# Joining the end of one graph layer with the node stage of the next: layer 2 to layer 3 of a four-layer graph network

## The chip, the cores and the metric

The kernel runs on one core of a Trainium2 chip. The metric is the device time of one execution in microseconds. The engines are TensorE (PE), VectorE (DVE), ScalarE (ACT), GpSimd (POOL) and SyncE (SP, which issues transfers). Every engine runs its own list of instructions in order and waits on semaphores that others count up.

## The reference, cut to what matters

There are 6,250 nodes with 256 features and 100,000 edges, sorted by destination. Four layers add to `x`, each from `h = relu(layernorm(x))`. The change lies between layers 2 and 3, both attention layers:

```
# layer 2: one softmax over all edges and self loops, 4 heads
h = (relu(layernorm(x)) @ W2).reshape(n, 4, 64)
scores = sum(leaky(h[src]) * a_src) + sum(leaky(h[dst]) * a_dst)
w = softmax(scores, axis=0)
x = x + segment_sum(h[src] * w, dst) + b2
# layer 3: a softmax per destination, 8 heads
h = (relu(layernorm(x)) @ W3).reshape(n, 8, 32)
a_src, a_dst = sum(h * att_src, -1), sum(h * att_dst, -1)
alpha = softmax per destination of leaky(a_src[src] + a_dst[dst])
x = x + relu(segment_sum(h[src] * alpha, dst) + b3)
```

## The kernel before, in words

Nodes lie in `NT` = 49 tiles of 128 partitions; `x`, and the sums `agg` (256 features, 8 heads' denominators, 8 maxima), stay in SBUF. A layer is a node stage (`nodes`), an edge stage that gathers rows of a table in HBM and adds them into `agg`, and an end that adds the result to `x`. Stages are blocks, with a barrier of all engines between them. Inside a block the order on each engine is written out by hand, with semaphores between engines; no scheduler moves anything.

`nodes(2)` and `nodes(3)` first take the statistics of all 49 tiles on DVE (`bn_stats`, L517), then the mean, the variance, ACT's square root (L466) and DVE's `rstd` and `shift` (L527, L528). A pipeline over tiles with two buffers of everything follows: ACT normalizes a tile (L473), PE transposes it (L588), ACT copies that (L479), PE multiplies by the weights (L597), ACT takes the product into `row` (L503), DVE computes the scores out of the row (L563 in layer 2 alone, L565, L566, and small copies L570 to L573), SP stores features and source scores into `head_table` (L443). ACT takes a product only once the store from the same `row` buffer, two tiles earlier, has landed.

`attention_edges(2)` leaves sums over edges with local maxima. `finish_global` turns them into the softmax over everything. A head of small DVE instructions works on 392 elements (L1352 to L1371): exponents on ACT, the maximum over partitions on POOL (L1389), the total by a product on PE (L1402). It gives `m`, the factor of every node's sum, and `own`, the factor of the node's own features. Meanwhile SP loads all old features back from `head_table` (L1343), and the bias behind them (L1344). Then DVE makes five passes over 12,544 elements per partition: `agg` times `m` (L1380), `h` times `own` (L1381), their sum (L1382), the bias (L1383), the sum into `x` (L1384). After the barrier comes `nodes(3)`. `attention_edges(3)` begins with a memset on POOL (L954), its gathers (L963) and small memsets on DVE.

Of the kernel before, what the change touches and what calls it, by code (L numbers as in the profile page):

```python
# [65 lines left out]


def freed(eng, sem, value):

    if not isinstance(value, int) or value > 0:  # L70
        eng.wait_ge(sem, value)
# [43 lines left out]
def flat(ap):  # L115
    return ap.rearrange("a b -> (a b)")
# [209 lines left out]
def nodes(nc, t, ins, layer):  # L326
# [4 lines left out]
    attention = layer >= 2  # L331
    pairs = R // 2 if layer == 1 else 0
    ctx = ExitStack()
    with ctx:
# [8 lines left out]
        weight = {0: "L0_gnn_weight", 1: "L1_gnn_weight", 2: "L2_gnn_W", 3: "L3_gnn_W"}[layer]  # L343
# [19 lines left out]
        if attention:  # L363
            heads = 4 if layer == 2 else H
# [9 lines left out]
        n_weights = {0: 1, 1: 2, 2: 3, 3: 3}[layer]  # L374
# [36 lines left out]
        with nc.Block() as block:  # L411
            @block.sync
            def _(sp):
                if layer == 1:
                    for c in range(2):
                        sp.dma_start(w[:, c, :].rearrange("p (r o) -> p r o", r=R),
                                     ins[weight][:, c * P:(c + 1) * P, :].rearrange("r p o -> p r o")).then_inc(weights_in, 16)
                    with nc.allow_non_contiguous_dma(reason="small gate weights"):
                        for c in range(2):
                            sp.dma_start(gate_w[:, c, :], ins["L1_gnn_gate_weight"][:, c * P:(c + 1) * P, 0].rearrange("r p -> p r")).then_inc(weights_in, 16)  # L420
                else:
                    src = ins[weight] if layer != 3 else ins[weight].rearrange("f h d -> f (h d)")
                    sp.dma_start(w[:, :, :], src.rearrange("(c p) o -> p c o", p=P)).then_inc(weights_in, 16)
# [5 lines left out]
                if layer == 3:  # L429
                    for k, n in enumerate(("L3_gnn_att_src", "L3_gnn_att_dst")):  # L430
                        sp.dma_start(att[:, k, :], flat(ins[n]).partition_broadcast(P)).then_inc(weights_in, 16)
# [76 lines left out]
            def _(dve):  # L508
# [31 lines left out]
                def finish(it, par):  # L540
# [8 lines left out]
                    if attention:  # L549
                        dve.wait_ge(taken[par], it + 1)  # L550
                        feats = row[:, par, 0:F]
                        base = 5 if layer == 2 else 3
                        k0 = (it * 2 + par) * base + n_links
# [8 lines left out]
                        if layer == 2:  # L562
                            step(nc.vector.scalar_tensor_tensor(act_h[:, :], feats, 0.2, feats, ALU.mult, ALU.max))  # L563
                            feats = act_h[:, :]
# [6 lines left out]
                        if layer == 2:  # L571
                            nc.vector.tensor_copy(t["src_score"][:, here, :].rearrange("p a (h r) -> p (a h) r", r=rep), dup[0]).then_inc(chain, 1)
# [4 lines left out]
                if attention:  # L577
                    dve.wait_ge(chain, n_links + NT * (5 if layer == 2 else 3))
# [743 lines left out]
def finish_global(nc, t, ins):  # L1322


    ctx = ExitStack()
    with ctx:
        def sb(n, shape, dt=F32):
            return ctx.enter_context(nc.sbuf_tensor("f2_" + n, shape, dt))

        sem = ctx.enter_context(semaphores(nc, "f2_"))  # L1330

        h = sb("h", [P, NT, F])
        bias = sb("bias", [P, F])
        m, own, q, top, low = (sb(n, [P, NT, H]) for n in ("m", "own", "q", "top", "low"))
        best, best_all, part, inv = (sb(n, [P, H]) for n in ("best", "best_all", "part", "inv"))
        pz = ctx.enter_context(nc.psum_tensor("f2_pz", [P, 512], F32))
        h_in, bias_in, chain, best_ready, all_ready, exp_in, exp_out, part_ready, z_ready = (
            sem(n) for n in ("h_in", "bias_in", "chain", "best_ready", "all_ready", "exp_in", "exp_out", "part_ready", "z_ready"))
        everywhere = [P, NT, H]
        with nc.Block() as block:  # L1340
            @block.sync
            def _(sp):
                sp.dma_start(h[:, :, :], t["head_table"].rearrange("(t p) f -> p t f", p=P)[:, :, 0:F]).then_inc(h_in, 16)  # L1343
                sp.dma_start(bias[:, :], ins["L2_gnn_b"].partition_broadcast(P)).then_inc(bias_in, 16)  # L1344

            @block.vector
            def _(dve):
                link = Chain(dve, chain)
                agg, x = t["agg"], t["x"]
                den, tail = agg[:, :, F:F + H], agg[:, :, F + H:W]  # L1350

# [4 lines left out]
                nc.vector.tensor_tensor(own[:, :, :], t["src_score"][:, :, :], top[:, :, :], ALU.subtract).then_inc(exp_in, 1)  # L1356
                link(nc.vector.tensor_tensor(q[:, :, :], top[:, :, :], t["dst_score"][:, :, :], ALU.add))
                link(nc.vector.tensor_tensor(q[:, :, :], q[:, :, :], t["valid"][:, :].rearrange("p (t h) -> p t h", h=H), ALU.add))
                nc.vector.tensor_reduce(best[:, :], q[:, :, :].rearrange("p t h -> p h t"), AX.X, ALU.max).then_inc(best_ready, 1)
                dve.wait_ge(all_ready, 1)  # L1360
                nc.vector.tensor_tensor(q[:, :, :], q[:, :, :], best_all[:, :].unsqueeze(1).to_broadcast(everywhere), ALU.subtract).then_inc(exp_in, 1)
                dve.wait_ge(exp_out, 3)
# [3 lines left out]
                nc.vector.reduce_sum(part[:, :], low[:, :, :].rearrange("p t h -> p h t"), AX.X).then_inc(part_ready, 1)  # L1366
                dve.wait_ge(z_ready, 1)
# [3 lines left out]
                link(nc.vector.tensor_tensor(own[:, :, :], own[:, :, :], q[:, :, :], ALU.mult))  # L1371

                def by_head(x_):
                    return x_.rearrange("p t (h c) -> p t h c", h=H)

                heads = [P, NT, H, C]
                feats = agg[:, :, 0:F]
                dve.wait_ge(h_in, 16)
                dve.wait_ge(bias_in, 16)
                link(nc.vector.tensor_tensor(by_head(feats), by_head(feats), m[:, :, :].unsqueeze(3).to_broadcast(heads), ALU.mult))  # L1380
                link(nc.vector.tensor_tensor(by_head(h[:, :, :]), by_head(h[:, :, :]), own[:, :, :].unsqueeze(3).to_broadcast(heads), ALU.mult))  # L1381
                link(nc.vector.tensor_tensor(h[:, :, :], h[:, :, :], feats, ALU.add))  # L1382
                link(nc.vector.tensor_tensor(h[:, :, :], h[:, :, :], bias[:, :].unsqueeze(1).to_broadcast([P, NT, F]), ALU.add))  # L1383
                link(nc.vector.tensor_tensor(x[:, :, :], x[:, :, :], h[:, :, :], ALU.add))  # L1384

            @block.gpsimd
            def _(pool):
                pool.wait_ge(best_ready, 1)
                nc.gpsimd.partition_all_reduce(best_all[:, :], best[:, :], P, RMAX).then_inc(all_ready, 1)  # L1389

            @block.scalar
            def _(act):
                act.wait_ge(exp_in, 1)
                nc.scalar.activation(m[:, :, :], m[:, :, :], ACT.Exp).then_inc(exp_out, 1)
                nc.scalar.activation(own[:, :, :], own[:, :, :], ACT.Exp).then_inc(exp_out, 1)
                act.wait_ge(exp_in, 2)
                nc.scalar.activation(q[:, :, :], q[:, :, :], ACT.Exp).then_inc(exp_out, 1)

            @block.tensor
            def _(pe):  # L1400
                pe.wait_ge(part_ready, 1)
                nc.tensor.matmul(pz[:, 0:H], t["ones"][:, :], part[:, :], start=True, stop=True).then_inc(z_ready, 1)  # L1402
# [38 lines left out]
def program(nc, ins, out):  # L1441
    ctx = ExitStack()
    with ctx:
        def sb(name, shape, dt=F32):
            return ctx.enter_context(nc.sbuf_tensor(name, shape, dt))
# [33 lines left out]
        finish_global(nc, t, ins)  # L1479
        nodes(nc, t, ins, 3)  # L1480
# [23 lines left out]
```

## Time and profile before

| what | us |
|---|---|
| median of three runs (6362.42 to 6369.39) | 6363.52 |
| the profiled execution's own time | 6360.82 |
| its span, from the first to the last instruction | 6359.0 |
| DVE busy in the span | 3951.9 (62%) |
| PE busy | 4158.8 (65%) |
| POOL busy | 3773.2 (59%) |
| ACT busy | 2031.7 (32%) |
| mean granted TensorE clock (1 is 2.4 GHz) | 0.748 |

The busy shares are means over about a dozen stages, each with another limit, so they do not tell what one stage costs. Times in the sections below are microseconds from the span's start. A row of the order of time names the start, the duration, the engine, the line of the kernel, the operation and the operands, and in brackets how long the engine stood idle before it and what ended that.

### The profile page before, as it was taken

What the parts mean: (1) busy time and instruction counts of PE and PEld (TensorE: products, weight loads), DVE (VectorE), ACT (ScalarE), POOL (GpSimd) and SP (SyncE); (2) the same over time, 40 slices, a digit from 0 to 9 for tenths busy, and PEclk for the clock granted to TensorE, in tenths of its full rate; (3) what the DMA queues carried; (4) which work ended last, traced back from release to release, by engine and by line L of the source; (5) the groups of instructions that cost most, each with busy time, mean ns of one, the idle gap of its engine ahead of it and who ended that gap; (6) DMA issues with size and microseconds to landing.
All of it is one profiled execution on the core that took longest, in us unless ns stands there. A gap on an engine that the chain in (4) does not pass through costs nothing. (4 is left out here: it accounts for less than half of the span.)

```text
span 6359.0 us, 88176 instructions
## 1 busy us (share of the span) xinstructions
PE 4158.8 (65%) x13609; PEld 2650.1 (42%) x13610; DVE 3951.9 (62%) x13629; ACT 2031.7 (32%) x5887; POOL 3773.2 (59%) x3386
## 2 busy tenths in 40 slices
PE   1645454555509999789888854666666257777774
PEld 0544444444404444333333333444444135555553
DVE  2444444444452222466666677888888879999998
ACT  0322222222202222100000024555555157666663
POOL 2488888888820000377777724777777027777773
PEclk9877777777759999855555567787888587777777
DMA  5767676766673444333333322444444135555553
GB/s 188 167 103 106 103 106 103 106 105 103 103 210 132 145 145 145 124 101 101 101 101 101 101 59 86 112 111 111 111 112 111 54 96 161 157 156 157 161 156 113
DMA packets 492510, 766.84 MB, mean 121 GB/s; under 512 B 69206, under 2 KB 383980, under 8 KB 492262
## 3 DMA queue, kind: packets, MB, share of 16 engines
q0 software_dynamic: 240736, 445.53, 33.1%
q1 hardware_dynamic: 251606, 319.83, 15.6%
q14 instruction: 155, 1.27, 0.1%
q8 instruction: 13, 0.21, 0.0%
HBM read 505.58 MB, written 265.39 MB: 121 GB/s over the span
## 5 line engine op out<-in xcount | busy, mean ns | idle before, releaser
L963 POOL DMA_INDIRECT a_rows<-head_table,a_index x1664 | 1596.7, 960 | 544.9 <-issue 379.3
L732 POOL DMA_INDIRECT sums<-e_sums,e_index x832 | 1309.7, 1574 | 420.4 <-DMA sums<-e_sums,e_index 170.8
L801 POOL DMA_INDIRECT e_rows<-msg_table,e_index x832 | 828.9, 996 | 1088.5 <-DVE e_index L812 836.2
L1286 PE MATMUL a_psum<-a_rows,a_S 128*128 128x272 f32 (+1 forms) x3328 | 1195.9, 518 | 78.1 <-DVE agg L1181 75.9
L864 PE MATMUL e_psum<-e_rows,e_S 128*128 128x256 f32 x1664 | 948.2, 680 | 148.9 <-DMA e_rows<-msg_table,e_index 98.2
L1286 PEld LDWEIGHTS a_psum<-a_rows,a_S 128*128 128x128 f32 x3328 | 806.5, 258 | 290.9 <-DVE agg L1181 122.8
L694 PE MATMUL e_psm<-e_M,e_S 128*128 128x128 f32 x1664 | 384.3, 424 | 758.9 <-DVE e_unused L671 758.9
L1181 DVE TENSOR_TENSOR agg<-agg,a_psum 128x128 f32 (+2 forms) x3328 | 801.1, 284 | 98.8 <-PE a_psum L1286 66.1
L864 PEld LDWEIGHTS e_psum<-e_rows,e_S 128*128 128x128 f32 x1664 | 402.0, 298 | 695.1 <-DMA e_rows<-msg_table,e_index 348.6
L694 PEld LDWEIGHTS e_psm<-e_M,e_S 128*128 128x128 f32 x1664 | 357.0, 326 | 799.4 <-issue 773.1
L608 PE MATMUL n_pm<-agg,n_hT 128*128 128x512 f32 x1568 | 687.3, 596 | 0.0
L843 DVE TENSOR_TENSOR agg<-agg,e_psum 128x128 f32 x1664 | 381.8, 283 | 281.3 <-PE e_psum L864 276.6
L681 DVE TENSOR_TENSOR e_index<-e_off,e_stage 128x8 int32<-128x8 f32 x104 | 17.9, 172 | 835.0 <-DMA sums<-e_sums,e_index 835.0
L991 ACT ACTIVATE a_S<-col_no,a_stage 128x128 f32<-128x128 f32 x1664 | 508.0, 388 | 0.1
L1160 DVE TENSOR_TENSOR a_rows<-a_rows,a_bank_top 128x2048 f32<-128x2048 f32 x208 | 471.8, 2268 | 0.0
L608 PEld LDWEIGHTS n_pm<-agg,n_hT 128*128 128x128 f32 x1568 | 295.2, 191 | 353.0 <-issue 353.0
L466 ACT ACT_TABLE_LOAD x3 | 3.8, 1283 | 1371.0 <-DVE n_var L525 1371.0
L547 DVE TENSOR_TENSOR n_msg<-n_pm,n_gate 128x512 f32<-128x512 f32 x196 | 135.5, 691 | 492.9 <-PE n_pm L608 492.9
L700 PE MATMUL e_psum<-agg,e_SM 128*128 x1664 | 430.1, 417 | 0.1
L713 ACT COPY e_SM<-e_psm 128x512 f32<-128x512 f32 x208 | 121.7, 585 | 925.1 <-PE e_psm L694 925.1
L1269 PE MATMUL a_bank_join<-ident,a_join_up 1*72 1x1 f32 x208 | 35.5, 170 | 561.1 <-DVE a_join_down L1085 561.1
L700 PEld LDWEIGHTS e_psum<-agg,e_SM 128*128 128x128 f32 x1664 | 355.3, 220 | 52.5 <-issue 0.2
(208 smaller groups left out, 5487.6 us busy)
## 6 DMA issues: line engine op xcount, KB each, us to landing
msg_table<-n_msg SPq DMA_DIRECT2D x49, 2048.0 KB, 7.5
e_srow<-src_step SPq DMA_DIRECT2D x104, 512.0 KB
a_loc_row<-loc_step SPq DMA_DIRECT2D x104, 512.0 KB
a_rows<-head_table,a_index POOLq DMA_INDIRECT x1664
sums<-n_zero SPq DMA_DIRECT2D x4, 6400.0 KB, 41.1
f_part<-sums SPq DMA_DIRECT2D x28, 896.0 KB
sums<-e_sums,e_index POOLq DMA_INDIRECT x832
e_rows<-msg_table,e_index POOLq DMA_INDIRECT x832, 2.7
```

The lines of the kernel that those rows point to most:

```text
L608: last = nc.tensor.matmul(pm[slot][:, :], hT[:, par, c, :], w[:, c, p * 2 * F:(p + 1) * 2 * F], start=c == 0, stop=c == 1)
L694: last = nc.tensor.matmul(p_sm[half][:, g % 4, :], S[:, u, g, :], M[:, u, g, :], start=True, stop=True)
L700: last = nc.tensor.matmul(p_sum[pair][:, g % 2, :], SM[:, u, g, :], t["agg"][:, bass.ds(tile[g], 1), 0:F].rearrange("p a f -> p (a f)"), s ...
L732: nc.gpsimd.indirect_dma_start(t["sums"][k][:, :], bass.IndirectOffsetOnAxis(ap=index[:, u, g:g + 1], axis=0), sums[:, u, g, :], None, com ...
L801: nc.gpsimd.indirect_dma_start(rows[:, u, g, :], None, t["msg_table"][:, :], bass.IndirectOffsetOnAxis(ap=index[:, u, g:g + 1], axis=0)).t ...
L843: nc.vector.tensor_tensor(row[:, cols], row[:, cols], p_sum[g // 2][:, g % 2, cols], ALU.add).then_inc(added, 1)
L864: last = nc.tensor.matmul(p_sum[g // 2][:, g % 2, :], S[:, u % 2, g, :], rows[:, u, g, :], start=True, stop=True)
L963: nc.gpsimd.indirect_dma_start(rows[:, u, g, 0:F + H], None, t["head_table"][:, :], bass.IndirectOffsetOnAxis(ap=index[:, u, g:g + 1], axi ...
L991: last = nc.scalar.activation(S[:, u, g, :], t["col_no"][:, :], ACT.Abs, bias=stage[:, u, g, LOC:LOC + 1], scale=-1.0)
L1160: nc.vector.tensor_tensor(feats, feats, weight, ALU.mult).then_inc(s["weighed"], 1)
L1181: nc.vector.tensor_tensor(here[:, cols], here[:, cols], p_sum[g % 4][:, cols], ALU.add).then_inc(s["added"], 1)
L1286: nc.tensor.matmul(p_sum[g % 4][:, 0:WL], S[:, u, g, :], rows[:, u, g, 0:WL], start=True, stop=True).then_inc(s["sum_done"], 1)
```

## The change

`finish_global` and `nodes(3)` go, and one block, `middle`, takes their place. The head stays, with four DVE instructions added that fold layer 3's attention vectors into 16 more columns of its weights, so that the product yields features and scores (`W` = 272 columns) and DVE computes none. The old features come in seven loads of seven tiles, two buffers. POOL multiplies them by `own`. DVE works per chunk of seven tiles: `agg` times `m`, the sum into `x`, the old features into `x`, seven `bn_stats`, the small statistics. ACT takes the chunk's square root and then normalizes, copies and takes its tiles, PE turns and multiplies them, while DVE is at the next chunk. `row` has four buffers; POOL copies each tile's destination scores out of it, and ACT waits for that copy and for the store before it reuses a buffer. Layer 2's bias is added to `x` by POOL, tile by tile, during `nodes(2)`, once the tile has been normalized. All loops of `middle` are written out rather than run as loops of the engine.

```
     # nodes(), layer 2
+            if attention:
+                @block.gpsimd
+                def _(pool):
+                    pool.wait_ge(bias_in, 16)
+                    for i in range(NT):
+                        pool.wait_ge(normed[i % 2], i // 2 + 1)
+                        last = nc.gpsimd.tensor_tensor(t["x"][:, i, :], t["x"][:, i, :], bias[:, :], ALU.add)
+                    last.then_inc(biased, 1)
+                    pool.wait_ge(biased, 1)
...
-def finish_global(nc, t, ins):
+def middle(nc, t, ins):
+    TC = 7
+    NC = NT // TC
+    RR = 4
...
             @block.sync
+                def load(c):
+                    freed(sp, s["old_used"], c - 1)
+                    sp.dma_start(old_h[:, c % 2, :, :], head_rows[:, chunk(c), 0:F]).then_inc(h_in[c % 2], 16)
...
+                for i in range(NT):
+                    if i % TC == 0 and i // TC + 2 < NC:
+                        load(i // TC + 2)
+                    sp.wait_ge(taken[i % 2], i // 2 + 1)
+                    sp.dma_start(head_rows[:, i, :], row[:, i % RR, 0:F + H]).then_inc(stored[i % RR], 16)
...
             @block.vector
+                dve.wait_ge(s["w_in"], 16)
+                dve.wait_ge(s["att_in"], 32)
+                for c in range(2):
+                    link(nc.vector.tensor_tensor(folded[:, :, :], w[:, c, 0:F].unsqueeze(1).to_broadcast([P, 2, F]), att[:, :, :], ALU.mult))
+                    link(nc.vector.reduce_sum(w[:, c, F:W].rearrange("p (k h) -> p k h", k=2), folded[:, :, :].rearrange("p k (h d) -> p k h d", h=H), AX.X))
...
+                nc.vector.tensor_tensor(own[:, :, :], own[:, :, :], q[:, :, :], ALU.mult).then_inc(s["own_set"], 1)
                 link(nc.vector.tensor_tensor(m[:, :, :], m[:, :, :], q[:, :, :], ALU.mult))
...
-                link(nc.vector.tensor_tensor(h[:, :, :], h[:, :, :], bias[:, :].unsqueeze(1).to_broadcast([P, NT, F]), ALU.add))
-                link(nc.vector.tensor_tensor(x[:, :, :], x[:, :, :], h[:, :, :], ALU.add))
+                for c in range(NC):
+                    some = chunk(c)
+                    feats, xs, st = agg[:, some, 0:F], x[:, some, :], stats[:, c % 2, :, :]
+                    link(nc.vector.tensor_tensor(by_head(feats), by_head(feats), spread(m[:, some, :]), ALU.mult))
+                    link(nc.vector.tensor_tensor(xs, xs, feats, ALU.add))
+                    dve.wait_ge(s["old_scaled"], c + 1)
+                    nc.vector.tensor_tensor(xs, xs, old_h[:, c % 2, :, :], ALU.add).then_inc(s["old_used"], 1)
+                    dve.wait_ge(s["old_used"], c + 1)
+                    for k in range(TC):
+                        nc.vector.bn_stats(st[:, k, :], x[:, c * TC + k, :]).then_inc(s["stat_done"], 1)
...
             @block.gpsimd
+                pool.wait_ge(s["own_set"], 1)
+                def scale_old(c):
+                    pool.wait_ge(h_in[c % 2], 16 * (c // 2 + 1))
+                    old = old_h[:, c % 2, :, :].rearrange("p t (h c) -> p t h c", h=H)
+                    nc.gpsimd.tensor_tensor(old, old, own[:, chunk(c), :].unsqueeze(3).to_broadcast([P, TC, H, C]), ALU.mult).then_inc(s["old_scaled"], 1)
+                scale_old(0)
+                scale_old(1)
+                for c in range(NC):
+                    for i in range(c * TC, (c + 1) * TC):
+                        pool.wait_ge(taken[i % 2], i // 2 + 1)
+                        nc.gpsimd.tensor_copy(t["dst_score"][:, i, :], row[:, i % RR, F + H:W]).then_inc(s["dst_set"], 1)
+                        if i == c * TC + 3 and c + 2 < NC:
+                            scale_old(c + 2)
...
             @block.scalar
+                def take(i):
+                    act.wait_ge(prod[i % 2], i // 2 + 1)
+                    if i >= RR:
+                        act.wait_ge(stored[i % RR], 16 * (i // RR))
+                        act.wait_ge(s["dst_set"], i - RR + 1)
+                    nc.scalar.copy(row[:, i % RR, :], pm[i % 2][:, 0:W]).then_inc(taken[i % 2], 1)
...
+                for i in range(NT):
+                    if i % TC == 0:
+                        act.wait_ge(s["var_ready"], i // TC + 1)
+                        nc.scalar.activation(std[:, :], var[:, :], ACT.Sqrt, bias=eps[:, 0:1]).then_inc(s["std_ready"], 1)
+                        act.wait_ge(s["scale_ready"], i // TC + 1)
...
-        finish_global(nc, t, ins)
-        nodes(nc, t, ins, 3)
+        middle(nc, t, ins)
```

How the order on DVE changes, at the end of layer 2's head: before (names `f_` are `finish_global`'s), the last instructions of the head are followed by the five long passes and the barrier's branches.

```order
L1369 TENSOR_TENSOR f_q<-f_q,f_inv 128x392
L1370 TENSOR_TENSOR f_m<-f_m,f_q 128x392
L1371 TENSOR_TENSOR f_own<-f_own,f_q 128x392
L1380 TENSOR_TENSOR agg<-agg,f_m 128x49x256
L1381 TENSOR_TENSOR f_h<-f_h,f_own 128x12544
L1382 TENSOR_TENSOR f_h<-f_h,agg 128x12544
L1383 TENSOR_TENSOR f_h<-f_h,f_bias 128x12544
L1384 TENSOR_TENSOR x<-x,f_h 128x12544
L1340 UNCONDITIONAL_BRANCH
```

After it (names `m_` are `middle`'s), the same place holds one chunk of seven tiles, and six more like it.

```order
L1432 TENSOR_TENSOR m_q<-m_q,m_inv 128x392
L1433 TENSOR_TENSOR m_own<-m_own,m_q 128x392
L1434 TENSOR_TENSOR m_m<-m_m,m_q 128x392
L1439 TENSOR_TENSOR agg<-agg,m_m 128x7x256
L1440 TENSOR_TENSOR x<-x,agg 128x1792
L1442 TENSOR_TENSOR x<-x,m_old_h 128x1792
L1445 BN_STATS m_stats<-x 128x6 x7
L1448 TENSOR_TENSOR m_diff<-m_stats 128x7
L1449 TENSOR_TENSOR m_mean<-m_stats 128x7
L1450 TENSOR_TENSOR m_var<-m_stats 128x7
L1451 SCALAR_TENSOR_TENSOR m_diff<-m_diff 128x7
L1452 SCALAR_TENSOR_TENSOR m_var<-m_var,m_diff 128x7
```

Five passes over all tiles became three over a chunk; `own` is ready before `m`; the statistics follow the sum chunk by chunk.

POOL between layer 2's last gather and layer 3's first memset, before: the maximum over partitions alone.

```order
L1386 UNCONDITIONAL_BRANCH
L1389 ISA
L1389 ISA f_best_all<-f_best 128x8
L1340 UNCONDITIONAL_BRANCH
L64 ISA x2
L952 UNCONDITIONAL_BRANCH
L954 MEMSET a_rows 128x32x16
```

After, POOL at the same place: the maximum, two multiplications of old features, and then score copies with one multiplication a chunk among them.

```order
L1460 ISA m_best_all<-m_best 128x8
L1466 ISA
L1466 TENSOR_TENSOR m_old_h<-m_old_h,m_own 128x1792 x2
L1473 COPY dst_score<-m_row 128x8 x4
L1466 TENSOR_TENSOR m_old_h<-m_old_h,m_own 128x1792
L1473 COPY dst_score<-m_row 128x8 x7
```

POOL had nothing to do there but one reduction; now seven multiplications and 49 copies stand on it, and DVE's third pass of each chunk waits for the multiplication.

## Rows read from the trace of the kernel before

**Rows 1.** Stretches: us, busy of PE, PEld, DVE, ACT, POOL; PEclk, DMA share, GB/s.

```profile
4982.10:5055.00 72.90, 0.00 (x0) 0.00 (x0) 66.12 (x5) 0.00 (x0) 0.00 (x0) 0.50 0.08 25
5055.00:5076.00 21.00, 0.00 (x0) 0.00 (x0) 17.94 (x57) 1.62 (x2) 0.00 (x0) 0.50 0.09 25
...
3757.00:3875.00 118.00, 75.60 (x278) 48.81 (x276) 101.63 (x289) 54.38 (x139) 0.00 (x0) 0.87 0.16 54
5084.00:5175.00 91.00, 60.84 (x265) 38.42 (x262) 70.29 (x175) 51.34 (x131) 0.00 (x0) 1.00 0.18 64
```

**Rows 2.** Order of time, from layer 2's last edges to layer 3's first.

```profile
4966.96 0.40 SPq L1343 DMA_DIRECT2D f_h<-head_table  x1
...
4975.59 0.57 DVE L1361 TENSOR_TENSOR f_q<-f_q,f_best_all 128x392 f32<-128x392 f32 x1 [3.65 <-POOL f_best_all L1389]
...
4981.53 0.57 DVE L1371 TENSOR_TENSOR f_own<-f_own,f_q 128x392 f32<-128x392 f32 x1
4988.57 13.22 DVE L1380 TENSOR_TENSOR agg<-agg,f_m 128x12544 f32<-128x12544 f32 x1 [6.48 <-DMA f_bias<-in_L_gnn_b]
...
5041.61 13.22 DVE L1384 TENSOR_TENSOR x<-x,f_h 128x12544 f32<-128x12544 f32 x1
...
5182.74 0.16 DVE L573 COPY n_row<-n_score 128x8 f32<-128x8 f32 x1
...
5185.66 0.52 POOL L954 MEMSET a_rows<- 128x512 f32 x1 [210.11 <-POOLq L65]
```

**Rows 3.** Order of time, one turn of layer 3's tile pipeline.

```profile
5122.20 0.59 ACT L473 ACTIVATE n_h<-x,n_shift,n_rstd 128x256 f32 x1
...
5122.85 0.44 PE L588 MATMUL n_pT<-ident,n_h 128*128 128x128 f32 x2 [0.27 <-ACT n_h L473]
...
5123.12 1.12 PE L597 MATMUL n_pm<-n_w,n_hT 128*128 128x256 f32 x4
...
5124.21 0.38 ACT L503 ACTIVATE n_row<-n_pm 128x256 f32<-128x256 f32 x1 [1.16 <-DMA head_table<-n_row]
```

**Rows 4.** Groups by line and shape: busy us, mean ns of one, idle before.

```profile
L565 DVE TENSOR_TENSOR n_weighed<-n_row,n_att 128x512 f32<-128x512 f32 x49 | 33.9, 693 | 18.8 <-ACT n_row L503 18.8
L566 DVE TENSOR_REDUCE n_score<-n_weighed 128x16 f32<-128x512 f32 x49 | 33.6, 686 | 1.7
...
L517 DVE BATCH_NORM_STATS2 n_stats<-x x49 | 16.1, 416 | 0.2 <-issue 0.2
...
L1436 DVE TENSOR_TENSOR agg<-agg,f_inv 128x1792 f32<-128x1792 f32 x7 | 14.1, 2019 | 0.0
...
L1174 DVE TENSOR_TENSOR agg<-agg,a_scale 128x8 f32 x208 | 32.6, 157 | 0.0
...
L466 ACT ACT_TABLE_LOAD x3 | 3.8, 1283 | 1371.0 <-DVE n_var L525 1371.0
```

**Rows 5.** Transfers by line: KB each, median us from issue to landing.

```profile
head_table<-n_row SPq DMA_DIRECT2D x49, 132.0 KB, 1.7
```

**Rows 6.** POOL's instructions on the tile of gathered rows: ns min/median/max.

```profile
L954 POOL MEMSET a_rows<- x2: 524/524/524, 3879.3 to 5185.7; 128x512 f32 x2
```

**Rows 7.** Order of time in layer 2's edge loop, POOL's gathers beside DVE.

```profile
4013.34 1.08 POOL L963 DMA_INDIRECT a_rows<-head_table,a_index  x1 [0.30 <-issue]
...
4375.33 2.27 DVE L1160 TENSOR_TENSOR a_rows<-a_rows,a_bank_top 128x2048 f32<-128x2048 f32 x1
...
4376.15 0.94 POOL L963 DMA_INDIRECT a_rows<-head_table,a_index  x1 [0.30 <-issue]
...
4377.40 1.62 POOL L963 DMA_INDIRECT a_rows<-head_table,a_index  x1 [0.30 <-issue]
4377.53 0.29 DVE L1083 TENSOR_TENSOR_SCAN a_join_up<-a_split_up,a_last_up 1x72 f32<-1x72 f32 x1
...
4763.18 1.07 POOL L963 DMA_INDIRECT a_rows<-head_table,a_index  x1 [0.30 <-issue]
```

**Rows 8.** Order of time, products of an early tile of layer 3's pipeline.

```profile
5080.48 1.92 PE L597 MATMUL n_pm<-n_w,n_hT 128*128 128x256 f32 x4
```

More of the change, by code:

```diff
@@ L330, in nodes @@
     name = f"n{layer}_"
-    attention = layer >= 2
+    attention = layer == 2
     pairs = R // 2 if layer == 1 else 0
@@ L341, in both @@
             return [sem(n + "0"), sem(n + "1")]
-        weight = {0: "L0_gnn_weight", 1: "L1_gnn_weight", 2: "L2_gnn_W", 3: "L3_gnn_W"}[layer]
+        weight = {0: "L0_gnn_weight", 1: "L1_gnn_weight", 2: "L2_gnn_W"}[layer]
         if layer == 1:
@@ L363, in nodes @@
         if attention:
-            heads = 4 if layer == 2 else H
+            heads = 4
+            bias, bias_in, biased = sb("bias", [P, F]), sem("bias_in"), sem("biased")
             att = sb("att", [P, 2, F])
@@ L373, in nodes @@
         emptied = [sem(f"emptied{i}") for i in range(4)]
-        n_weights = {0: 1, 1: 2, 2: 3, 3: 3}[layer]
+        n_weights = {0: 1, 1: 2, 2: 3}[layer]
         def pipeline(eng, first, second):
@@ L428, in _ @@
                                      a[0, :, k * 64:(k + 1) * 64].partition_broadcast(P)).then_inc(weights_in, 16)
-                if layer == 3:
-                    for k, n in enumerate(("L3_gnn_att_src", "L3_gnn_att_dst")):
-                        sp.dma_start(att[:, k, :], flat(ins[n]).partition_broadcast(P)).then_inc(weights_in, 16)
+                    sp.dma_start(bias[:, :], ins["L2_gnn_b"].partition_broadcast(P)).then_inc(bias_in, 16)
                 def store(it, par):
@@ L577, in _ @@
                 if attention:
-                    dve.wait_ge(chain, n_links + NT * (5 if layer == 2 else 3))
+                    dve.wait_ge(chain, n_links + NT * 5)
             @block.tensor
@@ L1365, in _ @@
                 link(nc.vector.tensor_tensor(low[:, :, :], low[:, :, :], q[:, :, :], ALU.mult))
-                nc.vector.reduce_sum(part[:, :], low[:, :, :].rearrange("p t h -> p h t"), AX.X).then_inc(part_ready, 1)
-                dve.wait_ge(z_ready, 1)
+                nc.vector.reduce_sum(part[:, :], low[:, :, :].rearrange("p t h -> p h t"), AX.X).then_inc(s["part_ready"], 1)
+                dve.wait_ge(s["z_ready"], 1)
                 link(nc.vector.reciprocal(inv[:, :], pz[:, 0:H]))
@@ L1392, in _ @@
             def _(act):
[L1393 to L1397, printed above, removed]
+                act.wait_ge(s["exp_in"], 1)
+                nc.scalar.activation(m[:, :, :], m[:, :, :], ACT.Exp).then_inc(s["exp_out"], 1)
@@ new lines, in _ @@
+                nc.scalar.activation(own[:, :, :], own[:, :, :], ACT.Exp).then_inc(s["exp_out"], 1)
+                act.wait_ge(s["exp_in"], 2)
+                nc.scalar.activation(q[:, :, :], q[:, :, :], ACT.Exp).then_inc(s["exp_out"], 1)
+                act.wait_ge(s["eps_set"], 1)
+                def take(i):
[4 more added lines that the diff above has]
+                    nc.scalar.copy(row[:, i % RR, :], pm[i % 2][:, 0:W]).then_inc(taken[i % 2], 1)
@@ new lines, in copy @@
+                def copy(i):
+                    freed(act, prod[i % 2], i // 2)
+                    act.wait_ge(turned[i % 2], i // 2 + 1)
+                    nc.scalar.copy(hT[:, i % 2, :, :].rearrange("p c n -> p (c n)"), pT[i % 2][:, 0:F]).then_inc(copied[i % 2], 1)
+                for i in range(NT):
[3 more added lines that the diff above has]
+                        act.wait_ge(s["scale_ready"], i // TC + 1)
+                    freed(act, turned[i % 2], i // 2)
+                    nc.scalar.activation(h[:, i % 2, :], t["x"][:, i, :], ACT.Relu, bias=shift[:, i:i + 1], scale=rstd[:, i:i + 1]).then_inc(normed[i % 2], 1)
+                    if i >= 1:
+                        copy(i - 1)
+                    if i >= 2:
+                        take(i - 2)
@@ L1399, in _, with turn @@
+                copy(NT - 1)
+                take(NT - 2)
+                take(NT - 1)
             @block.tensor
             def _(pe):
-                pe.wait_ge(part_ready, 1)
-                nc.tensor.matmul(pz[:, 0:H], t["ones"][:, :], part[:, :], start=True, stop=True).then_inc(z_ready, 1)
+                pe.wait_ge(s["part_ready"], 1)
+                nc.tensor.matmul(pz[:, 0:H], t["ones"][:, :], part[:, :], start=True, stop=True).then_inc(s["z_ready"], 1)
+                def turn(i):
+                    pe.wait_ge(normed[i % 2], i // 2 + 1)
+                    freed(pe, copied[i % 2], i // 2)
+                    for c in range(2):
+                        last = nc.tensor.transpose(pT[i % 2][:, c * P:(c + 1) * P], h[:, i % 2, c * P:(c + 1) * P], t["ident"][:, :])
+                    last.then_inc(turned[i % 2], 1)
@@ new lines, in multiply @@
+                def multiply(i):
+                    pe.wait_ge(copied[i % 2], i // 2 + 1)
+                    freed(pe, taken[i % 2], i // 2)
+                    for c in range(2):
+                        last = nc.tensor.matmul(pm[i % 2][:, 0:W], hT[:, i % 2, c, :], w[:, c, :], start=c == 0, stop=c == 1)
+                    last.then_inc(prod[i % 2], 1)
+                pe.wait_ge(s["folds_set"], 1)
+                turn(0)
+                for i in range(1, NT):
+                    turn(i)
+                    multiply(i - 1)
```

99 lines of the change are left out of this document (63 added, 36 removed).

## The prediction

> **What bounds the kernel now.** I read the stretches by stage first, since no share of the whole span says what this one stage is worth. From 4982.1 to 5055.0 only DVE works: 66.12 us in five instructions, with PE, ACT and POOL at nothing; from 5055 to 5076 DVE alone again, then a pipeline of tiles in which no engine is full (PE 60.84 and DVE 70.29 of 91) [rows 1].
>
> Second, the order of time. Layer 2's edge loop ends before 4966.96, where the first transfer of the end is issued, and layer 3's begins at 5185.66: 218.7 us that no edge work overlaps. A head of small instructions on the scores runs from 4967 to 4982.10; DVE then waits until 4988.57 for the bias, queued behind the 6.3 MB load; then come the five long instructions, back to back [rows 2]. Third, one tile of the pipeline: ACT normalizes, PE turns and multiplies, ACT takes the product, DVE makes the scores. ACT's take starts 1.16 us late because the row's last store has not landed: two row buffers, and a store is a round trip. From 5076 to 5182.9 the 49 tiles take 2.2 us each, though PE needs less [rows 1 to 3].
>
> **The change, part by part.** *Removed.* The five instructions and the wait ahead of them (72.7 us from 4982.10 to 5054.8), the separate statistics (5055 to 5076) and DVE's two score instructions a tile, 33.9 and 33.6 us [rows 1, 2, 4]. What replaces them:
>
> *Head.* Four fold instructions stand on DVE after the last reduction of the head and before the subtraction that waits for POOL at 4975.59. Two have the shape of the old product (0.69 us) and two that of the old reduction (0.69): 2.9 us with gaps [rows 4]. They need the weights and attention vectors, queued behind one chunk of the load (0.9 MB). At the load's own rate (6.4 MB from 4966.96 to 4988.57, 0.30 MB/us [rows 2]) 1.4 MB take 4.7 us and land at about 4973.4, with a row store's 1.7 as the start-up [rows 5]. The fold then ends at 4976.3; with 0.6 for the two broadcast loads, whose own rate that row does not give, the head is 1.4 us longer (0 to 4): `own` ready at 4982.9, `m` at 4983.5.
>
> *A chunk on DVE.* Three passes over 1,792 elements, 2.02 us each by the same shape elsewhere, 6.2 with gaps; seven bn_stats, 16.1 us for 49, so 2.3; five small ones at 0.21, as the smallest DVE pass rows (0.157) plus a gap [rows 4]: 9.55. Then ACT's square root and two small ones, 0.85. Only chunk 0 pays the table load, 1.28 [rows 4].
>
> *A tile on ACT and PE.* No tile waits for its store any more: with four row buffers the store has four tiles. PE becomes the slower of the two: 0.27 from the first turn to the first product, 1.12 of products times 272/256, so 1.46 a tile; ACT has 0.60 and two copies like the take's 0.38 [rows 3]. Seven tiles: 10.2. The score columns ride in the product: 16 more columns, 0.07 us a tile inside the 1.46. The chunk's square root stands on ACT behind the previous chunk's tiles, so a chunk takes 10.2 + 0.8 = 11.0 where tiles bound it; DVE's 10.4 is hidden behind that.
>
> *POOL.* Seven times it multiplies 1,792 elements by a broadcast factor. No row has a two-input POOL instruction. The memset writes 512 in 0.524 [rows 6]: 1.8 us for 1,792 if operands cost nothing, 5.5 if each of two reads and a write cost as much. I take the middle, 3.7. The Trainium skill (GPSIMD Engine Reference, section 3.1) gives about 2.6 cycles per element at 1.2 GHz, which makes 3.9 us by my estimate; the forecast would be some 1.4 us later by it.
>
> *Do POOL and DVE run side by side?* The gathers answer half of it. One takes 0.94 us beside a DVE pass with an operand in PSUM (4375.33, 2.27 us), but 1.62 when it starts amid the scans whose operands are both in SBUF; each of the 34 gathers of more than 1.05 us from 4000 to 4800 (4013.34 the first, 4763.18 the last) starts between 0.15 us before and 0.8 after the first of such scans [rows 7]. So POOL waits while DVE reads two SBUF operands, and every pass of the new chunk is such a one. Whether POOL's longer instruction then holds DVE as well no row shows: 0 to 3.7 us each. I take the full price, as the nearest rows show exclusion, and a resource that one engine must wait for is hardly free for both the other way round.
>
> With it, chunk 0: POOL's first two multiplications each slip between DVE's passes, 7.4 us. DVE: 4983.5 + 7.4 + 6.2 + 2.3 + 1.05 + 1.7 + 0.45 = 5002.6, first tile ready. In each of the next five chunks POOL is released by the take of the fourth tile, about 5 × 1.46 + 1.4 = 8.7 us into the period, just when DVE ends its bn_stats (8.5) and turns to the small two-operand instructions. These wait 3.7 us: 8.7 + 3.7 + 0.9 + 0.85 = 14.1 a period. The sixth has no multiplication: 11.0. Then 5002.6 + 70.5 + 11.0 = 5084.1, seven last tiles with their drain 12.1, and from the last row to POOL's memset 2.8 as before (5182.9 to 5185.66) [rows 2]: 5099.0. The stage gives back 86.7 us.
>
> *Layer 2's node stage* gets 49 bias additions on POOL. They cost 0.26 to 0.8 each by the memset, and DVE is near its limit there (101.63 of 118) [rows 1, 6]. An addition that falls into the one-operand reduction costs nothing; one that POOL gets in ahead of the two-operand product holds it up to 0.5, POOL's middle price [rows 4, 6]. The 49 tiles take some 2.4 us each (118 us by 49); the moments at which that can happen, in the short copies and the pass ahead of the product, are some 0.9 of it: 0.2 a tile, 9 us (0 to 25). Nobody but the stage's end waits for POOL there.
>
> Sum: 86.7 - 9 = 78 us. The profiled execution took 6360.82, 1.8 more than its span; the median, 6363.52, is 2.7 above it, and I subtract from the median: **6285 us**. The bounds of POOL's price (seven times 1.9 us either way, 13), of the additions (-9, +16) and of the fold (-1, +3) give this case 6265 to 6307.
>
> **The rivals.** *POOL holds nobody.* Then a chunk is bound by tiles: 5002.6 - 7.4 + 66 + 3 (first tiles at the low clock) + 12.1 + 2.8 = 5079, and no cost in layer 2: 106.6 saved, 6257 us. For it: gathers run at 0.94 beside most DVE rows. Against it: rows 7's 1.62, and all of the chunk's passes have both operands in SBUF. The Trainium skill (SBUF — State Buffer, section "Who interferes with whom") speaks against it and against the change: a DVE instruction with two SBUF inputs and a GpSimd instruction that reads SBUF exclude each other for the whole instruction, whichever started first. The trace agrees as far as POOL's side goes, 1.62 against 0.94; by the page the sum is 6285, without it 6257.
>
> *The clock falls in each chunk's pause.* PE was granted 0.50 up to 5076, when it idled, and a tile's products took 1.92 us at the start [rows 1, 8]. Layer 2's same pipeline held 0.87, layer 3's 1.00 [rows 1]. The new stage pauses PE some 4 us in 14. At 1.2 GHz throughout (half of 2.4) products take about 1.95 and turns double their 0.27, 2.5 to 2.6 a tile, a chunk 18.2 + 1: 5002.6 + 6 × 19.2 + 20.6 + 2.8 = 5141, 44.5 saved less 9: 6328.
>
> *Slower than before.* POOL's multiplication with a broadcast factor is so slow that it bounds every chunk. Seven run one after another from 4982.9, with some 22 us from the last to the stage's end; the old 218.7 less layer 2's 9 is used up at (5185.7 - 9 - 22 - 4982.9) / 7 = 24.5 us each. At 30 it gives 6402. For it: no row prices this form. Against it: 24.5 us is 13.7 ns an element, the memset 1.02 [rows 6].
>
> **How the numbers follow.** Exclusion as priced 0.70; nobody held 0.16; low clock 0.08; slower 0.05; no gain for a reason I do not see 0.01. A measurement of this kernel tells about 0.2% from no change, 13 us. The first three are all faster by more: faster 0.94, same 0.01, slower 0.05. The range reaches to the second case and into the third: 6248 to 6318.
>
> **What the profile would show.** DVE's chunk passes: if they stay at 2.02 us but start late, or last 4 to 6 beside POOL's rows, exclusion held DVE; if period and passes are 11.0 and 2.02, it did not. POOL's multiplication near 3.7 us. The granted clock near 1.00 between 5005 and 5095. Layer 2's node stage 0 to 25 us longer, with DVE's second pass late. The first edge memset of layer 3 about 78 us earlier. I am wrong if the POOL rows are several times longer, if ACT waits for POOL's score copies (row buffers held), or if an engine stalls between rows for no reason in the trace.

## The result and the profile after

| | kernel before | changed kernel |
|---|---|---|
| median, us (lowest to highest) | 6364.27 (6362.42 to 6369.39, 4 runs) | 6403.40 (6401.69 to 6405.72, 4 runs) |
| span of the profiled execution, us | 6359.0 | 6400.8 |

The ratio is 1.0061, with a 95% interval of 1.0049 to 1.0073. The changed kernel is 39 us slower, where 78 us faster was forecast.

The first reading is by stage. These are the stretches of the kernel before: its length in us, the busy time of PE, PEld, DVE, ACT and POOL, the granted clock, the DMA share and GB/s. They are layer 2's node stage, its edge stage, the stage that the change replaces, and layer 3's edge stage.

```profile
3731.00:3879.00 148.00, 80.36 (x294) 52.38 (x294) 122.30 (x352) 59.69 (x149) 0.00 (x0) 0.80 0.14 48
3879.30:4966.90 1087.60, 684.18 (x2496) 472.00 (x2496) 929.90 (x3440) 547.12 (x2081) 801.89 (x833) 0.80 0.40 108
4967.00:5185.60 218.60, 70.86 (x296) 45.71 (x296) 173.58 (x276) 61.19 (x152) 0.39 (x1) 0.73 0.19 63
5185.70:6305.00 1119.30, 802.60 (x3328) 595.74 (x3328) 1023.58 (x3861) 758.78 (x2289) 795.83 (x833) 0.77 0.52 153
```

The same stretches of the changed kernel:

```profile
3740.00:3907.90 167.90, 96.83 (x294) 62.27 (x294) 142.38 (x352) 59.68 (x149) 39.18 (x49) 0.66 0.13 43
3908.00:4999.00 1091.00, 691.57 (x2496) 475.95 (x2496) 930.43 (x3440) 546.97 (x2081) 803.95 (x833) 0.79 0.40 108
4999.40:5123.50 124.10, 69.04 (x296) 50.17 (x296) 96.57 (x142) 60.81 (x158) 46.82 (x58) 0.79 0.35 110
5123.50:6346.00 1222.50, 823.40 (x3328) 611.08 (x3328) 1025.29 (x3860) 760.54 (x2289) 793.39 (x833) 0.74 0.48 141
```

By the first instructions of each stage the account is this. The joined stage lasts 124.0 us instead of 218.7 (4999.43 to 5123.48): 94.7 back, 8 more than forecast. Layer 2's node stage is 19.7 longer (168.1 for 148.4), its edge stage 3.8. Layer 3's edge stage, from its first DVE memset to the end's first instruction, is 1223.9 us instead of 1120.2: **103.7 us longer, though no line of its code was edited**. The stages ahead of layer 2 took 9.0 more, which lies in layer 0 (below). Together 19.7 + 3.8 + 103.7 + 9.0 - 94.7 = 41.5, of the 41.8 by which the spans differ.

So the question is layer 3's edge stage first. The engines do the same work in it (DVE 1025 us of busy time for 1024, POOL 793 for 796). The waits of the two kernels in that loop, engine and line, who was waited for, us in total, times, longest; first the kernel before:

```profile
PE a_bank_join L1269 <- DVE a_join_down L1085: 245.5, 98, 3.2
...
POOL a_rows L963 <- PE a_psum L1286: 79.9, 197, 1.2
ACT a_bank_top L1023 <- DVE a_z L1144: 67.9, 80, 1.7
```

and the changed kernel:

```profile
PE a_bank_join L1274 <- DVE a_join_down L1090: 319.8, 98, 6.5
ACT a_bank_top L1028 <- DVE a_z L1149: 251.1, 97, 4.9
POOL a_rows L968 <- PE a_psum L1291: 189.0, 221, 5.3
...
DVE a_growth L1162 <- issue: 80.3, 23, 4.2
```

ACT and PE wait longer for DVE, and DVE has a wait that it did not have: 23 times, 3.5 us on average, for nothing that the profile shows. The order of time tells where. These are DVE's last and first instruction of successive batches (start us, us, idle before):

```profile
5569.87 0.41 DVE L1080 TENSOR_TENSOR_SCAN a_top<-a_new_dst,a_bank_turn 72x128 f32<-72x128 f32 x1
5573.97 0.16 DVE L1162 TENSOR_SCALAR a_growth<-a_z 1x8 f32<-1x8 f32 x1 [3.69 <-issue]
...
5584.23 0.41 DVE L1080 TENSOR_TENSOR_SCAN a_top<-a_new_dst,a_bank_turn 72x128 f32<-72x128 f32 x1
5584.72 0.25 DVE L1162 TENSOR_SCALAR a_growth<-a_z 1x8 f32<-1x8 f32 x1
...
5616.67 0.41 DVE L1080 TENSOR_TENSOR_SCAN a_top<-a_new_dst,a_bank_turn 72x128 f32<-72x128 f32 x1
5620.63 0.16 DVE L1162 TENSOR_SCALAR a_growth<-a_z 1x8 f32<-1x8 f32 x1 [3.55 <-issue]
```

Every fourth batch DVE stands still, and four batches are one turn of the hardware loop: L1162 is the first instruction behind the jump back to the loop's head. The DMA queues of the same stretches (packets, MB, share) show what moves then. In layer 3's loop of the kernel before:

```profile
q14 instruction: 8, 0.07, 0.0%
```

and of the changed kernel:

```profile
q14 instruction: 122, 1.00, 0.3%
```

That is some five packets of 8 KB a turn, on the queue that brings instructions. Layer 2's loop has them in both kernels (125 and 124 packets; 63.7 and 62.7 us of DVE's waits at the same place). **Theory F:** DVE's loop no longer stays in the instruction store across the jump, and is fetched again in each turn. The program's own count fits: layer 3's loop has 348 DVE instructions, and it now begins 62 instructions further on in DVE's program as built (the trace, which leaves some records out, gives 58, and the sorting of places below is the same with either), because the new stage has more of them than the old ones had. The Trainium skill (Runtime: NRT & Kernel Launch, section "Instruction fetch mechanics") says that an engine's store is refilled in blocks of 256 instructions, and that a taken branch to a block outside the two held makes the engine wait for a fetch; the trace agrees on the wait at the jump, and the blocks are tested below. Rivals: the stage's data are slower to reach (D), or another engine's code is fetched (E).

### The profile page after: what moved, and what is told of

Same layout as the page of the kernel before. It is cut to its first block and busy times, and to the rows that moved or that the text cites. A ratio compares the mean times of both kernels' runs of the same rounds, so it can differ in the third digit from the quotient of the medians.

```text
span 6400.8 us, 87426 instructions
## 1 busy us (share of the span) xinstructions
PE 4200.4 (66%) x13609; PEld 2682.5 (42%) x13610; DVE 3899.8 (61%) x13495; ACT 2033.0 (32%) x5893; POOL 3869.9 (60%) x3491
## 5 line engine op out<-in xcount | busy, mean ns | idle before, releaser
L1291 PE MATMUL a_psum<-a_rows,a_S 128*128 128x272 f32 (+1 forms) x3328 | 1220.8, 527 | 81.9 <-DVE agg L1186 79.5
L1291 PEld LDWEIGHTS a_psum<-a_rows,a_S 128*128 128x128 f32 x3328 | 822.9, 263 | 303.9 <-DVE agg L1186 127.1
```

The source lines that it names most:

```text
L1291: nc.tensor.matmul(p_sum[g % 4][:, 0:WL], S[:, u, g, :], rows[:, u, g, 0:WL], start=True, stop=True).then_inc(s["sum_done"], 1)
```

## The experiments

All pads are one-column memsets on VectorE that write dead scratch, at a moment when it idles; they shift the place of later VectorE instructions and do nothing else. Each kernel was timed against the kernel before on the same chip, and ratios are to that.

**e1: shift layer 3's loop alone.** The edit, behind the last chunk of `middle`, where DVE idles 13.62 us:

```
+                for j in range(64):
+                    nc.vector.memset(low[:, j // H, j % H:j % H + 1], 0.0)
```

> The changed kernel with 64 one-column memsets on VectorE behind its last chunk, where it idles 13.6 us before layer 3's edge stage; they write a dead scratch tile, and all else is as it was. They move only the place of VectorE's later instructions in its program. Theory F (fetch): layer 3's edge loop, 348 instructions of VectorE's program, now lies so that its code is read again at each jump back (23 stalls of VectorE at L1162, 80.3 us, 122 instruction packets beside 8 before); the change moved it by 62 instructions. By F the stalls go, the instruction packets in the loop fall below 15, the stage falls from about 1223 us to about 1120, and the time from 6403 to 6300 (6290 to 6310). Rival D (the stage's data: new places of tiles in memory, the new order of the head rows' stores, scores out of the matrix product): 6403 within 6, with the 23 stalls still there. Rival E (code of another engine, ScalarE's or TensorE's, is fetched again): 6403 within 6.

Measured 6309.62 us against 6375.95, ratio 0.9899 (0.9882 to 0.9915). The edge stage is back at 1123.3 us, the loop has 11 instruction packets, and the stalls are gone. Its row as a stretch is that of the kernel before, the clock too (0.77):

```profile
5130.00:6252.00 1122.00, 808.73 (x3328) 600.03 (x3328) 1024.19 (x3860) 757.57 (x2289) 796.02 (x833) 0.77 0.52 152
```

Every tile, transfer and order of the changed kernel is still there, so rival D falls; only DVE's program moved, so rival E falls. The lower clock (0.74) went with the stalls, so it was no cause of its own.

**e3: the same fault in the kernel before.** The same two lines with 48 memsets, on `t["src_score"]`, in `nodes` for layer 3 behind the instruction of L528.

> The kernel before with 48 one-column memsets on VectorE in layer 3's node stage, where it idles until the first tile's product; nothing of the change is in it. Theory F: they push layer 3's loop to a place like the one it has in the changed kernel, so the stalls appear at L1157 in that loop and the stage is 100 us longer: 6364 to about 6465 (6445 to 6480). Rivals D and E: 6364 within 6, as no datum, tile or order is changed.

Measured 6465.84, ratio 1.0145 (1.0129 to 1.0162): 90 us slower (101 forecast) from 48 memsets written into idle time. The edge stage takes 1209.5 us instead of 1120.2, and the stalls stand at the loop's head, as forecast.

**e2 and e4: both loops.** 96 and 150 memsets behind DVE's first instruction (on columns of `t["agg"]`), where it waits for a load.

> The changed kernel with 96 one-column memsets on VectorE at the very start, where it waits 12 us for a load; both attention loops of its program move by 96 instructions. Theory F: with the places counted in the program, neither layer 2's loop (324 instructions, 23 stalls of 62.7 us in all, 124 instruction packets) nor layer 3's is then fetched again: layer 3's stage gives 100 us back and layer 2's 60 to 100, so 6203 to 6243. Rival D: 6403 within 6. If the stalls of layer 2 are hidden behind other engines: about 6300.

> The kernel before with 150 one-column memsets on VectorE at the very start, behind a load it waits for. Theory F: layer 2's loop is no longer fetched again and layer 3's stays free, so the time falls by what layer 2's 23 stalls (63.7 us) hold up: 6264 to 6304. Rivals D and E: 6364 within 6. If layer 2's stalls are hidden: 6364 too, but without the stalls at L1157.

Both missed. e2: 6389.71, ratio 1.0021 (1.0011 to 1.0031). Layer 2's loop is free (7 packets), but layer 3's stalls again (121 packets, 85.5 us, stage 1217.3). e4: 6485.62, ratio 1.0169 (1.0152 to 1.0186); both loops stall (123 and 121 packets; layer 3's stage 1245.6). The places had been chosen with blocks of 256. A place is here the number of the loop's first instruction in DVE's program as built, less whole blocks; only the differences between places matter below. By blocks of 256 layer 3's free starts, 75 (kernel before) and 201 (e1), have stalled ones at 123 (e3) and 137 (changed kernel) between them and stalled ones at 225 (e4) and 233 (e2) on the other side: no single stretch of starts is free. Counted in rounds of 128 they sort cleanly: layer 3's loop free at 73 and 75, stalled at 9, 97, 105 and 123; layer 2's, of 324 instructions, free at 78, stalled at 4 and 110. Free layer 2 also turned out to be worth little: its stage went from 1091.4 to 1080.6 us, since DVE then waits for ACT instead (84.1 us at the same line).

**e5 and e6: both loops free, with and without the change.** 80 memsets at the start in both; 106 behind the last chunk (changed kernel), 40 in layer 3's node stage (before).

> The changed kernel with 80 one-column memsets on VectorE at the start and 106 behind its last chunk. The loops that stalled so far began at 4, 9, 97, 105, 110 and 123 of the program's VectorE instructions counted in rounds of 128, those that did not at 73, 75 and 78; the pads put layer 2's loop at 62 and layer 3's at 67. Theory F: neither loop is fetched again (instruction packets under 15 in each, no stalls at L1162 of the kind). Layer 3 gives its 100 us back as with 64 memsets, layer 2 little (its stage was 12.6 us shorter without its stalls): 79 us below the kernel before, ratio 0.9876 (0.985 to 0.990). Rival: a rule by rounds of 256 instead of 128 would leave layer 3's loop stalled: 25 us above the kernel before.

> The kernel before with 80 memsets on VectorE at the start and 40 in layer 3's node stage: the same two places, 62 and 67, without any of the change. Theory F: layer 3's loop is free as it was, layer 2's becomes free: 10 to 15 us below the kernel before, ratio 0.998. What then lies between this one and the changed kernel with both loops free is the change itself: about 66 us by the comparison made so far, 39 us the other way by the plain one. If layer 2's 63.7 us of stalls held up its stage in full: 0.990.

Measured e5 6284.73, ratio 0.9869 (0.9854 to 0.9884), and e6 6352.61, ratio 0.9975 (0.9965 to 0.9986). All four loops are free (10 and 8 packets in e5, 5 and 10 in e6). With the loops at equal places **the change is worth 6352.6 - 6284.7 = 67.9 us** (55 to 75 between the nearest and the farthest of their runs); e1 against the kernel before, with layer 2's loop stalled in both, gave 66.3.

**e9, e10, e11: what decides the place.** e10 and e11 have 85 and 125 memsets instead of 106. In e9 the loop itself is longer, in DVE's `batch` of the edge stage:

```
+                    if leaky:
+                        for j in range(11):
+                            nc.vector.memset(t["src_score"][:, j, 0:1], 0.0)
```

> The changed kernel with both loops at the free places (62 and 67), and 11 one-column memsets more in each batch of layer 3's loop, so that the loop has 392 VectorE instructions instead of 348; the 44 ahead of the loop are taken off the padding, so it begins where it did. Theory F in its closer form (a loop runs without fetching when it lies within three rounds of 128, that is 384 instructions; which places are free follows from its length): 392 fit nowhere, so stalls and more than 100 instruction packets come back in that loop, and the time is 100 to 135 us above the kernel with 348 (6285): 100 for the stalls and up to 35 for the memsets. Rival P (only the place where the loop begins counts): no stalls, 5 to 35 us above.

> The changed kernel, layer 2's loop at 62, layer 3's (348 instructions) at 46 instead of 67. Theory F in its closer form: a loop of 348 has 37 free places in 128; 73 and 75 are among them, so this one may be free or not, but not both 46 and 86. Free: about 6285; not free: about 6385. Rival Q (a larger store, more free places): free at both.

> The same with layer 3's loop at 86. Theory F in its closer form: at most one of 46 and 86 is free, 6285 if free and 6385 if not. Rival Q: both free.

e10 is free: 6283.08, ratio 0.9878 (0.9849 to 0.9907), 7 packets, stage 1123.5. e11 is not: 6402.57, ratio 1.0059 (1.0036 to 1.0082), 122 packets, stage 1243.2. So the five starts measured from 46 to 75 of 128 are free for 348 instructions (46, 67, 68, 73 and 75; 68 is e7's below), and 86 is not. That fits three rounds, which leave 384 - 348 + 1 = 37 free places, and it speaks against rival Q, a larger store. e9: 6396.60, ratio 1.0050 (1.0035 to 1.0066), where e5 had 0.9869. Its waits in the loop:

```profile
DVE a_growth L1164 <- issue: 86.7, 23, 4.8
```

where e5 has only waits for other engines at that line:

```profile
DVE a_growth L1164 <- ACT a_z L1031: 6.0, 12, 1.5
```

The memsets inside the stage are 20.1 us of DVE time, and the stage is 116 us longer; the other 96 come with the stalls, as in the loops of 348. The place was that of e5, and the length alone brought the stalls, so rival P, which counts only the place, falls. In these loops, then, one lies free when its instructions touch no more than three rounds of 128. That differs from the two blocks of 256 that the Trainium skill states on that page, by which a loop of 392 could lie free as well; the measured places decide here. The rule is fitted to three lengths of loop and their places; how the chip itself counts was not seen.

**e7 and e8: layer 2's bias.** e8 leaves the bias out; e7 adds it on DVE in each chunk, with the vector loaded by SP behind the attention vectors (pads adjusted so that the loop starts at 68):

```
                     link(nc.vector.tensor_tensor(xs, xs, feats, ALU.add))
+                    link(nc.vector.tensor_tensor(xs, xs, bias[:, :].unsqueeze(1).to_broadcast([P, TC, F]), ALU.add))
```

> The changed kernel with both loops free, and layer 2's bias added by VectorE in each of the seven chunks (one operation on 1792 columns more) and no longer by GpSimd beside the node stage. Theory X (two-operand exclusion): the node stage of layer 2 falls by 20 us to about 148, and the joined stage rises by up to 14 (seven times 2.02 us, VectorE being its bound): 6 us (0 to 12) below the same kernel with GpSimd's adds. Rival K (the stage is long for its low granted clock, 0.66): the node stage stays at about 168, and the time rises by 14.

> The changed kernel with both loops free and layer 2's bias added nowhere (its output leaves that bias out). Theory X: the products of layer 2's node stage (L571) come back from about 1.1 us to 0.69, the stage from 168 to 148, and the time is 20 us (17 to 24) below the same kernel with the adds. Rival K: no more than 5 us.

The groups of DVE and POOL in layer 2's node stage of the changed kernel, which answer to those of [rows 4] (busy us, mean ns; before, the same stage had L565, L566 and L563 at 692, 686 and 425 ns):

```profile
L571 DVE TENSOR_TENSOR n_weighed<-n_act_h,n_att 128x512 f32<-128x512 f32 x49 | 43.8, 894 | 1.7
L572 DVE TENSOR_REDUCE n_score<-n_weighed 128x8 f32<-128x512 f32 x49 | 33.6, 686 | 1.7
L569 DVE SCALAR_TENSOR_TENSOR n_act_h<-n_row 128x256 f32<-128x256 f32 x49 | 30.5, 623 | 10.6 <-issue 5.4 <-ACT n_row L511 5.1
...
L466 POOL TENSOR_TENSOR x<-x,n_bias 128x256 f32<-128x256 f32 x49 | 39.2, 800 | 136.2 <-ACT n_h L481 136.2
```

The reduction with one operand is unchanged, and both passes with two operands in SBUF are 0.2 us longer in the mean: 0.4 a tile, 19.6 us for 49. The mean hides two cases. In 44 of the 49 tiles exactly one of the two passes is held, in 24 of them L571 by 0.41 us and in 20 of them L569 by 0.49, as in these two neighbours:

```profile
3830.91 0.42 DVE L569 SCALAR_TENSOR_TENSOR n_act_h<-n_row 128x256 f32<-128x256 f32 x1
3831.04 0.89 POOL L466 TENSOR_TENSOR x<-x,n_bias 128x256 f32<-128x256 f32 x1 [2.28 <-ACT n_h L481]
3831.37 1.10 DVE L571 TENSOR_TENSOR n_weighed<-n_act_h,n_att 128x512 f32<-128x512 f32 x1
...
3833.86 0.73 POOL L466 TENSOR_TENSOR x<-x,n_bias 128x256 f32<-128x256 f32 x1 [1.93 <-ACT n_h L481]
3833.95 0.91 DVE L569 SCALAR_TENSOR_TENSOR n_act_h<-n_row 128x256 f32<-128x256 f32 x1 [0.26 <-issue]
```

In e8 the stage is 145.1 us against e5's 164.6, and the time 6267.53, ratio 0.984 (0.9826 to 0.9853), 17.2 us below e5. In e7 it is 145.0, with L561 at 691 ns, and the granted clock is 0.84 over the tiles instead of 0.68, so the low clock went with the longer tiles (against rival K). The joined stage grows from 124.6 to 133.6, and e7 takes **6275.62 us, ratio 0.9854 (0.9839 to 0.9869)**. That is the fastest kernel here with the whole computation: 94 us below the kernel before on the same chip, and faster than the changed one, whose ratio to the kernel before is 1.0061.

## Why the prediction was wrong

**The step that failed** is the sum, "86.7 - 9 = 78 us". It has terms for the two stages that the edit touches and none for the rest of the kernel, and so takes layer 3's edge stage as unchanged. That stage lost 103.7 us (e1 gives them back, e3 produces them without the change). The rows to ask the question stood in the trace of before: DVE's 63.7 us of issue waits at the head of layer 2's loop and 125 instruction packets there, against 8 packets in layer 3's. One attention loop of the two was being fetched in each turn, and the change altered the length of the program ahead of the other. The prediction named "an engine stalls between rows for no reason in the trace" as a sign that it is wrong, but had no price for it.

**Slower than before** did happen, by none of the rivals' mechanisms. POOL's multiplication, which the slower rival needed at 24.5 us, has a median of 3.2; that this rival's example of 6402 lies beside the measured 6403 is chance. The bounds written for the forecast's own case, 6265 to 6307, are also narrower than their terms make: added up they give 6262 to 6317.

**The joined stage: right in mechanism, 8 us too dear.** The rows of chunk 0, and of a later chunk:

```profile
5016.06 3.45 POOL L1466 TENSOR_TENSOR m_old_h<-m_old_h,m_own 128x1792 f32<-128x1792 f32 x1 [9.01 <-DVE m_own L1433]
5016.48 4.91 DVE L1439 TENSOR_TENSOR agg<-agg,m_m 128x1792 f32<-128x1792 f32 x1
...
5042.72 3.21 POOL L1466 TENSOR_TENSOR m_old_h<-m_old_h,m_own 128x1792 f32<-128x1792 f32 x1
5042.82 3.12 DVE L1451 SCALAR_TENSOR_TENSOR m_diff<-m_diff 128x7 f32<-128x7 f32 x1
...
5046.83 2.02 DVE L1439 TENSOR_TENSOR agg<-agg,m_m 128x1792 f32<-128x1792 f32 x1
```

DVE's pass of 2.02 us takes 4.91 beside POOL's, and a small one of 0.17 takes 3.12: DVE is held as POOL is in [rows 7], and the rival "POOL holds nobody" is out. This is also where the rule of the Trainium skill on that exclusion (SBUF — State Buffer, "Who interferes with whom") now agrees with the trace for DVE's side. Term by term: the first tile's scale was ready 34.4 us after the stage's start (forecast 35.6); the six periods to the last chunk's took 76.1 (81.5), the five with a multiplication 12.7 to 13.4 each instead of 14.1, with POOL at 3.2 instead of 3.7, and the last 10.9 (11.0); the end took 13.5 (14.9).

**The tiles** came 1.21 us apart at the end (mean of four, 5112.13 to 5116.97), not 1.46, with ACT's three instructions back to back, so that the waits for stores of [rows 3] are gone as forecast:

```profile
5113.27 0.39 ACT L1492 COPY m_row<-m_pm 128x272 f32<-128x272 f32 x1
...
5113.55 0.60 ACT L1505 ACTIVATE m_h<-x,m_shift,m_rstd 128x256 f32<-128x256 f32 x1
...
5114.05 0.36 ACT L1497 COPY m_hT<-m_pT 128x256 f32<-128x256 f32 x1
...
5114.55 0.39 ACT L1492 COPY m_row<-m_pm 128x272 f32<-128x272 f32 x1
```

The granted clock over the tiles was 0.90, not "near 1.00"; at the start of a chunk four products still took 2.02 us, as in [rows 8]. The seven tiles of the chunk that starts at 5099.15 took 10.1 us together, beside 10.2 forecast: slow first tiles and fast last ones make up for each other, so that sum agrees by luck. The rival of a low clock throughout did not come about.

**The head** was as forecast: `own` was ready 16.5 us after the start (15.9), the folds waiting 2.75 us for the attention vectors.

**Layer 2's node stage** was mis-sized: 9 forecast, 19.7 measured (19.6 by e5 and e7), inside its bounds of 0 to 25. The forecast had one addition hold DVE by up to 0.5 us, but in only 0.9 of the 2.4 us of a tile, and took the two-operand product alone as held: 0.2 us a tile. A hold is 0.4 to 0.5 us, as forecast; it comes in nearly every tile, since L569, the pass ahead that reads one tile twice, is held too. An addition costs 0.73 us in the median, the upper end of the estimate.

**Layer 0** is a second place that the sum has no term for. From the first load of its node stage to the load of its bias behind its edges it takes 1674.6 to 1676.1 us in the four traces without the change and 1682.7 to 1686.0 in the nine with it (before 125.64 to 1800.98, after 123.33 to 1808.35). The wait that bounds its loop, DVE for the summing transfers, in the kernel before:

```profile
DVE e_index L681 <- DMA sums<-e_sums,e_index: 835.0, 102, 10.1
```

and in the changed one:

```profile
DVE e_index L686 <- DMA sums<-e_sums,e_index: 841.9, 102, 10.1
```

The transfers are as many, and each turn is slightly longer; instruction packets are few in both (4 and 3). Theory F does not explain it: memsets ahead of this loop (e2 and e5 with the change, e4 and e6 without) leave each time where it was. Why was not tested, and stays open.

By stages, e5 against e6 (loops at equal places) gives 93.6 us back in the joined stage, loses 19.5 in layer 2's node stage and 10.5 in layer 0, and is 5.1 better in layer 3's edges, which is no more than that stage varies between the kernels that do not stall (1118.6 to 1123.7). That makes 68.7, against 67.9 measured and 78 forecast.

## What to carry to other kernels

Before costing an edit, look for hardware loops downstream of it and count their instructions on each engine. If the profile shows instruction packets and issue waits at the head of one loop and not at the head of its like, a longer or shorter program ahead of it can move some 100 us either way, and the comparison measures that and not the edit alone. Then compare both kernels with the loops at equal places; 64 memsets in idle time were enough to set one here. A shorter loop body would leave more free places by the rule fitted here, but none was run. Second, work given to an idle engine is not free where the bounding engine's passes have both operands in SBUF: count every such pass, also one that reads the same tile twice.

## What the runs showed of the hardware

- A DVE loop that is fetched again costs about 3.5 to 4.4 us at each jump in layer 3 (80.3 us over 23 to 100.6 us over 23) and about five packets of 8 KB. Layer 3's edge stage took 1118.6 to 1123.7 us in the seven traces where it was free and 1209.5 to 1245.6 in the five with 348 instructions where it was not. More than the stall itself can be lost: 103.7 us for 80.3.
- The stalls of layer 2's loop, 55 to 67 us in all, cost its stage far less (1083.7 to 1093.4 with them in five traces, 1077.2 to 1080.6 without in eight), since DVE is not its bound: the wait for ACT takes their place.
- GpSimd multiplied 1,792 elements a partition by a broadcast factor in 3.2 us, and added 256 in 0.72, at the least.
